# Issuing the second scatter six transfers a step instead of four during the attention

**Profiler page.** The page is one execution under the profiler, slowest core; times in us unless marked ns, Lnnn a source line. Parts: engine busy times, 40 slices in busy tenths (PEclk is TensorE's granted clock), DMA queues, the critical chain, the costliest instruction groups (busy, mean ns, idle before and its releaser), DMA issues. The chain is left out here.

```text
span 1755.4 us, 27350 instructions
## 1 busy us (share of the span) xinstructions
PE 1569.4 (89%) x8683; PEld 993.4 (57%) x8683; DVE 1168.5 (67%) x3354; ACT 768.9 (44%) x2105; POOL 722.0 (41%) x1123
## 2 busy tenths in 40 slices
PE   5999999998998888888888996829998899999999
PEld 2444444447886666666666674617544787444443
DVE  4788888664544767777777885506586674668665
ACT  2333232224545666666666764517522554222222
POOL 1000488882214332323232014260388222888840
PEclk9999999999998998888899998859999999999999
DMA  9998455545871000000000000010255686665762
GB/s 188 224 259 242 111 137 140 134 107 158 224 198 31 19 22 17 19 18 19 19 21 19 6 6 26 18 47 1 74 132 144 176 224 182 139 144 134 155 133 60
DMA packets 202043, 181.31 MB, mean 103 GB/s; under 512 B 39408, under 2 KB 154288, under 8 KB 201904
## 3 DMA queue, kind: packets, MB, share of 16 engines
q1 hardware_dynamic: 175056, 132.34, 32.1%
q0 software_dynamic: 16384, 33.59, 7.1%
q10 hardware_dynamic: 10464, 13.63, 2.3%
HBM read 121.83 MB, written 57.67 MB: 102 GB/s over the span
## 5 line engine op out<-in xcount | busy, mean ns | idle before, releaser
L868 ACT ACTIVATE f_hid<-banks 128x512 f32<-128x512 f32 (+1 forms) x264 | 157.6, 597 | 506.3 <-PE banks L828 452.4
L488 POOL DMA_INDIRECT x_rows<-r_xk,r_idx x256 | 264.0, 1031 | 177.4 <-POOLq L1055 79.9
L840 PE MATMUL banks<-f_hid,wd 128*128 128x512 f32 x528 | 272.3, 600 | 10.2 <-DVE f_hid L903 10.2
L824 PE MATMUL banks<-r_xT_d,gu 128*128 128x512 f32 x528 | 275.2, 603 | 5.1 <-DMA wd<-in_L_ffn_We_down 3.5
L890 DVE TENSOR_TENSOR f_hid<-banks,f_hid 128x512 f32<-128x512 f32 (+1 forms) x264 | 181.5, 688 | 141.0 <-ACT f_hid L868 125.9
L828 PE MATMUL banks<-r_xT_d,gu 128*128 128x512 f32 x528 | 272.3, 597 | 0.0
L903 DVE TENSOR_TENSOR f_hid<-f_mix_wide,f_hid 128x512 f32<-128x512 f32 x256 | 175.9, 687 | 30.0 <-DMA f_mix_wide<-mix_rows 27.6
L840 PEld LDWEIGHTS banks<-f_hid,wd 128*128 128x128 f32 x528 | 99.1, 191 | 143.4 <-issue 120.7
L1386 ACT COPY a_probT<-banks 128x512 f32<-128x512 f32 x192 | 106.7, 587 | 159.2 <-PE banks L1249 109.6
L1228 PE MATMUL banks<-a_kT,a_qT 64*128 64x128 f32 (+1 forms) x1024 | 134.3, 386 | 44.4 <-issue 44.4
L828 PEld LDWEIGHTS banks<-r_xT_d,gu 128*128 128x128 f32 x528 | 100.5, 190 | 129.5 <-issue 126.6
(11 more groups left out here) (243 smaller groups left out, 2930.0 us busy)
## 6 DMA issues: line engine op xcount, KB each, us to landing
f_mix_wide<-mix_rows SPq DMA_DIRECT2D x124, 512.0 KB
x_rows<-zero ACTq DMA_DIRECT2D x12, 1024.0 KB, 6.6
f1q_xq<-x_rows SPq DMA_DIRECT2D x48, 256.0 KB, 3.2
y_rows<-f1q_yq SPq DMA_DIRECT2D x48, 256.0 KB, 2.4
f2q_xq<-x_rows SPq DMA_DIRECT2D x48, 256.0 KB, 3.2
y_rows<-f2q_yq SPq DMA_DIRECT2D x48, 256.0 KB, 2.7
x_rows<-r_xk,r_idx POOLq DMA_INDIRECT x256
wd<-in_L_ffn_We_down SPq DMA_DIRECT2D x7, 512.0 KB, 10.3
```

What stands on the lines that cost most here:

```text
L488: nc.gpsimd.indirect_dma_start(x_rows[:, :], bass.IndirectOffsetOnAxis(ap=b.idx[:, f, CT * k + t, j:j + 1], axis=0), b.xk[:, k, t, :], Non ...
L824: nc.tensor.matmul(gate_bank[g % 3][0:rows, :], w["gu"][:, 0, experts, :].rearrange("p e f -> p (e f)"), x, start=True, stop=True)
L840: mm = nc.tensor.matmul(acc[:, :], w["wd"][0:rows, 2 * p, :], d.hid[0:rows, g % HIDS, :], start=(p == 0), stop=(p == PAIRS))
L868: nc.scalar.activation(d.hid[0:rows, g % HIDS, :], gate_bank[g % 3][0:rows, :], ACT.Silu)\
```

**Starting point.**

- time, median of 3: 1760.63 us (1757.17 to 1765.57)
- profiled execution: time, span: 1757.1 us, 1755.4 us
- mean granted TensorE clock: 0.946
- busy: TensorE matmul: 1569.4 us, 89%
- busy: VectorE: 1168.5 us, 67%
- busy: ScalarE: 768.9 us, 44%
- busy: GpSimd: 722.0 us, 41%
- indirect transfers of the scatters (line 488), both FFNs: 256, mean 1031 ns on GpSimd

**Reference program.**

```python
def moe(x, p):                                  # x: 4096 x 128
    scores = sigmoid(x @ gate_w.T)
    tidx, tw = pick 4 of 8 groups, then the top 8 experts in them; weights normed, times 2.5
    y = sum over e of w_dense[:, e] * ((silu(x @ We_gate[e]) * (x @ We_up[e])) @ We_down[e])
    return y + silu(x @ Ws_gate) * (x @ Ws_up) @ Ws_down

x = x + 0.5 * moe(layernorm(x))
x = x + causal_attention(layernorm(x))          # 16 heads of 64
x = x + 0.5 * moe(layernorm(x))
```

**Patch.** In the attention `dispatch` issues six transfers a step from step 49 on. In 15 steps that is 90 of the 128 instead of 60, and 38 instead of 68 are left for the last stage. The function now takes a range of lists where it took the number of a half tile. The order of the transfers, the memsets behind those of the last stage and the first FFN's scatter are unchanged, and the `rstd` in the last stage still comes after 12 transfers.

```diff
-        def dispatch(i, spaced=True):
-            tile, half = divmod(i, 2)
-            k, t = divmod(tile, CT)
-            if t == 0 and half == 0:
-                pool.wait_ge(idx_done, k + 1)
-            for j in HALVES[half]:
+        def dispatch(lists, spaced=True):
+            for i in lists:
+                tile, j = divmod(i, TOPK)
+                k, t = divmod(tile, CT)
+                if t == 0 and j == 0:
+                    pool.wait_ge(idx_done, k + 1)
                 nc.gpsimd.indirect_dma_start(
                     x_rows[:, :], bass.IndirectOffsetOnAxis(ap=b.idx[:, f, CT * k + t, j:j + 1], axis=0),
                     b.xk[:, k, t, :], None).then_inc(scattered, 16)
...
-GATHER_STEP, ADD_LAG = 3, 4
+GATHER_STEP, SCATTER_STEP, ADD_LAG = 3, 6, 4
...
                 if k >= A_DISPATCH:
-                    dispatch(k - A_DISPATCH, spaced=False)
+                    m = SCATTER_STEP * (k - A_DISPATCH)
+                    dispatch(range(m, m + SCATTER_STEP), spaced=False)
...
-                dispatch(i)
+                dispatch(range(4 * i, 4 * i + 4))
...
-            for i in range(dispatched, 2 * SPARSE * CT):
-                if i == dispatched + 3:
-                    rstd_of(in_dense[0])
-                dispatch(i)
+            dispatch(range(dispatched, dispatched + 12))
+            rstd_of(in_dense[0])
+            dispatch(range(dispatched + 12, TOPK * SPARSE * CT))
```

More of the change, by code:

```diff
@@ L2164, in macaron @@
             attention(nc, w, x_all, banks, psum, rows, b, mix_rows, y_rows, first, second, gathered, added)
-        ffn_second(nc, w, x_all, psum, b, mix_rows, x_rows, y_rows, second, out_v, tiles // (SEQ // P) * (H // 4) - A_DISPATCH,
+        ffn_second(nc, w, x_all, psum, b, mix_rows, x_rows, y_rows, second, out_v, SCATTER_STEP * (tiles // (SEQ // P) * (H // 4) - A_DISPATCH),
                    gathered, added)
```

**Forecast.** The attention was taken as bound by the chain round TensorE, VectorE and ScalarE, with GpSimd on it where it issues transfers back to back. 1760.6 + 36 (attention) - 11 (last stage) = 1785.6 us, expected 1786, between 1771 and 1797.

**Outcome.** Slower: a run takes 1.9% more time than it did.

The changed kernel takes 1791.93 us (median; 1788.25 to 1796.22) against 1759.88 us before: slower, ratio of the means 1.0187, 95% interval 1.0169 to 1.0205. The profiled execution took 1791.46 us, with a span of 1789.7 us.

A forecast was written before the change was run, and what follows sets the result against it.

The forecast's parts named there:

- GpSimd is on the attention's path wherever it issues back to back: Attention: GpSimd should be off the TensorE, VectorE, ScalarE chain, but joins it in bursts of 12, 16 and 32 transfers.
- The price, read from two bursts: Attention: against 31.4 us for four steps without scatter, the burst of 16 costs 20.0 us, that of 12 22.0.
- The reading that the engines all but stop in that burst: Attention, burst of 32: in 35 us TensorE is busy 6.69 us, VectorE 3.02, ScalarE 1.66, at clock 0.60.
- +36 us in the attention: Attention: 30 more transfers of 1.26 us make 37.8 us, of which 36 count as stall.
- The allowance for the head of the burst: Attention: engines still get some work done at a burst's head, so 36 of the 37.8 us count as stall.
- -11 us in the last stage, and no more: Last stage: TensorE's 10.4 us wait for `x_rows` goes, plus perhaps 1 us of low clock; 11 us back.
- The rival, a stall of a fixed length: Attention: stall length not set by transfer count, so longer bursts cost nothing more; about 1750 us; faster had chance 0.06.
- That a transfer costs about its own issue time: Attention: a transfer issued back to back on GpSimd costs the attention about its own 1.26 us.

**Why the prediction held, and where its terms were off.**

The prediction was 1786 us, between 1771 and 1797; measured were 1791.9 us, against 1759.9 before. The main cause: the change moves 30 indirect transfers of the second scatter from the last stage, where nearly all of their time lay hidden behind a dense chunk, into the attention, where GpSimd issues them back to back and holds up the other engines with them, for 1.42 us a transfer at one issue every 1.26. The rest of the attention, from the `rstd` of step 47 to the last stage's first matmul, went from 225.6 to 268.0 us (+42.5), the last stage from 499.0 to 490.2 (-8.8); the sum, +33.7 us in the two traces, is what the times show (+32 us in the medians).

- **GpSimd is on the attention's path wherever it issues back to back**: right. With no transfer in the attention that rest of it took 158.0 us, with 60 it took 225.6, with 90 268.0 and with 120 299.9: 1.13, 1.22 and 1.18 us a transfer, at an issue every 1.26 us. As much work of VectorE and ScalarE lies in each.
- **The price, read from two bursts**: in part luck. The prediction took 31.4 us, the time of four earlier steps without transfers, as the base. So four steps of 51.4 us with a burst of 16 seemed to pay 20.0 us, just the 20.2 us that the burst lasts (for those with the burst of 12 it named routing work beside the burst, for these not). Without any transfer those same steps take 35.5 us, and the four steps ahead of them, with the burst of 12, 40.7 us. The two bursts cost 15.9 and 12.7 us, about 1.0 us a transfer; the equality with their length came from other work in these steps. The burst of 32 cost 39.1 us, 1.22 each. The reading that the engines all but stop in that burst was sound and carries the price.
- **+36 us in the attention** (30 transfers of 1.26 us, less 1.8 us for work done at a burst's head): under by 6.5 us; it was 42.5, or 1.42 us for each added transfer. Why more than the issue time isn't shown. A slower clock, which this term left out, may have a part: TensorE's matmuls of the same stretch were busy for 162.3 us before and 167.7 after, at a mean granted clock of 0.85 and 0.78; undisturbed they take 146.8 us at 1.00. But issue time and added busy time together make 43 us here, and 91 us for the first 60 transfers, which cost 67.6, so the fit is no proof. The allowance for the head of the burst doesn't show in these 30. In the next 30, from 90 to 120 transfers, the stretch grew by 31.9 us, 1.06 us each.
- **-11 us in the last stage, and no more**: the mechanism was right, the size 2 us too large. TensorE's wait of 10.4 us for the first load of `x_rows` went, and from the end of the dense chunk on the stage is 11.9 us shorter (407.7 to 395.8). But the dense chunk ahead of it took 94.4 us instead of 91.3, with a granted clock of 0.91 in its first 20 us where it had been 1.00; why was not tested. That the stage has no more to give shows with 8 transfers left in place of 38: 489.6 us against 490.2. With all 128 left it took 588.8 us.
- **The rival, a stall of a fixed length**: fell, as the stretch grew from 225.6 to 268.0 and 299.9 us with longer bursts. VectorE's longest single wait is no measure of it: 35.0 us in the burst of 32, 55.3 in that of 48 and 50.3 in that of 64, where a second wait of 29.4 us followed.
- **What the reading behind it got too simple.** That a transfer costs about its own issue time holds for long bursts alone (1.22 us in that of 32, 1.27 in those of 48 and 64). With the 90 held to their steps, in runs of six with pauses of some 5 us, the same transfers cost 0.68 us each and the kernel took 1741.6 us; with a short memset behind each 0.53 us, and 1727.2 us. My expectation after the result, that memsets would take away the whole stall (1686 us) and turn the change into a gain of 8 to 12 us, was wrong: with memsets at four a step the kernel took 1720.3 us, and going to six added 17.5 us to the attention and took 12.2 from the last stage.

It is the issuing and not the number of bytes: with a quarter of the bytes in each of the 90 transfers the kernel still took 1787.7 us, at 15 GB/s in the long burst instead of 53. The packets were as many; but with memsets between the transfers they were as many too, and a transfer cost 0.53 us instead of 1.22, so their number alone doesn't set the price either. What is held up is the way from TensorE to ScalarE and VectorE: transposes recorded until 1171.3 us were copied by ScalarE at 1199.7, while TensorE went on 0.10 to 0.15 us after ScalarE's copies. What in the chip does this wasn't isolated, nor what the memset, or GpSimd's wait for the memset before it, does that frees it.

ScalarE waited 25.38 us at a stretch for results of TensorE while GpSimd issued. The Trainium skill's page "SBUF — State Buffer", section "Who interferes with whom", says that a DMA never contends with a compute engine and that only the port pair shared by VectorE and GpSimd causes contention; its table gives ScalarE and TensorE ports of their own. As to the bytes that agrees with the run of a quarter of them (1787.7 us against 1791.9). But an engine that shares no port pair with GpSimd was held up while it issued, waiting for another such engine, TensorE; here the measurement decides.

**What to carry to other kernels.**

Work that moves off a stage is worth only the wait that it ends there: of the 30 transfers, about seven (10.4 us at 1.46 us each) were on the last stage's path, while every one of them was on the path where it was put; the 60 before them had been worth moving (89.8 us saved for 67.6). Before filling an engine that looks idle, look at what the others do while it works, and take the price against the same steps without that work: four steps with 12 transfers took 53.4 us, their neighbours without any 31.4, but they themselves 40.7 with the transfers taken out. If indirect transfers must go beside a tight chain between TensorE and others, break them up, with a short memset behind each or by tying them to the step, and then count the exchange again.

**What the runs showed of the hardware.**

In long bursts ScalarE's longest waits came out nearly equal, 25.34 us in the burst of 32 and 25.38 and 25.35 us in that of 48, though the bursts differ in length. It is no fixed figure: in the burst of 64 the longest was 38.6 us, and with a quarter of the bytes, in a burst of 48, 28.1 us. What sets it isn't shown. A GpSimd memset of 0.33 us behind each transfer brought the longest wait of VectorE from 55.3 us down to 4.6, while the transfers came only 0.2 us further apart (1.46 us instead of 1.26).
